# GpSimd memsets of 700 (500) elements once per two gathers, and 20 of 52 columns fetched on TensorE in four passes

## The diff under test

`NPE` and the column arguments go from 16 to 20 in four passes, so that GpSimd gathers 32 columns in place of 36 there. A memset stands before every second gather only, and is 128x700 in place of 128x300 (128x500 in the second attention pass, which still gathers 40 columns). With 5 groups of 4 columns to a chunk, an odd number, the double buffers of the relation pass are chosen by the group's place in two chunks.

```diff
-NPE = 16
+NPE = 20
 JP = J - NPE
 QC = 4
 NQ = NPE // QC
...
-PAUSE = 300
+PAUSE = 700
+SHORT_PAUSE = 500
+BURST = 2
...
-    def __init__(self, s, g, name="pause"):
-        self.g, self.cells, self.over = g, s.sb(name, [P, PAUSE]), s.sem(name + "_over")
+    def __init__(self, s, g, width=PAUSE):
+        self.g, self.cells, self.over = g, s.sb("pause", [P, width]), s.sem("pause_over")
...
         for j in range(self.cols):
-            self.pause.rest(pool, (turn * 2 + k) * self.cols + j, isinstance(turn, int) and turn == 0 and k == 0 and j == 0)
+            if j % BURST == 0:
+                self.pause.rest(pool, (turn * 2 + k) * (self.cols // BURST) + j // BURST,
+                                isinstance(turn, int) and turn == 0 and k == 0 and j == 0)
             self.gather_column(pool, table, k, j)
...
-        pause = Pause(s, g)
+        pause = Pause(s, g, SHORT_PAUSE if kinds else PAUSE)
...
                     for j in range(JG):
-                        pause.rest(pool, a.c * JG + j, fresh and a.k == 0 and j == 0)
+                        if j % BURST == 0:
+                            pause.rest(pool, a.c * (JG // BURST) + j // BURST, fresh and a.k == 0 and j == 0)
...
-                                 low_hot[q % 2][:, n, c * P:(c + 1) * P], short.column(part, n),
+                                 low_hot[at % 2][:, n, c * P:(c + 1) * P], short.column(part, n),
...
-            attention_pass(nc, g, "gat1_e", h1, FD, 16, [g.h[:, :, :], parts[:, :, 0:h1]], table1, g.expand["att1"],
+            attention_pass(nc, g, "gat1_e", h1, FD, 20, [g.h[:, :, :], parts[:, :, 0:h1]], table1, g.expand["att1"],
...
-        typed_attention_pass(nc, g, "typed_e", 16, [g.h[:, :, :], parts[:, :, 0:1]],
+        typed_attention_pass(nc, g, "typed_e", 20, [g.h[:, :, :], parts[:, :, 0:1]],
```

More of the change, by code:

```diff
@@ L1660, in build_low @@
                     for n in range(NLO):
-                        last = dve.tensor_scalar(low_hot[q % 2][:, n, :], low[k][:, q * QC * P:(q + 1) * QC * P],
+                        last = dve.tensor_scalar(low_hot[(k * NQ + q) % 2][:, n, :], low[k][:, q * QC * P:(q + 1) * QC * P],
                                                  g.low_f[:, n:n + 1], None, ALU.is_equal)
@@ L1669, in pick, with take @@
                     o.step(dve.tensor_tensor(picked[:, :, :, :],
-                                             found_ps[q % 2][:, :, 0:NHI * FD].rearrange("p c (f h) -> p c f h", h=NHI),
+                                             found_ps[(k * NQ + q) % 2][:, :, 0:NHI * FD].rearrange("p c (f h) -> p c f h", h=NHI),
                                              high_hot[k][:, q * QC:(q + 1) * QC, :].unsqueeze(2)
                                              .to_broadcast([P, QC, FD, NHI]), ALU.mult))
-                def take(o, G, q, fresh=False):
+                def take(o, G, at, fresh=False):
                     if not fresh:
                         dve.wait_ge(turned, G - 1)
-                    dve.tensor_reduce(h_row[q % 2][:, :].rearrange("p (c f) -> p c f", c=QC),
+                    dve.tensor_reduce(h_row[at % 2][:, :].rearrange("p (c f) -> p c f", c=QC),
                                       picked[:, :, :, :], AX.X, ALU.add)\
@@ L1756, in step @@
                         dve.wait_ge(dve_o, o.base + o.n)
-                        take(o, G - 1, q1, fresh=begin and at < 3)
+                        take(o, G - 1, at - 1, fresh=begin and at < 3)
                     if not (begin and at < 3):
@@ L1773, in drain @@
                     dve.wait_ge(dve_o, o.base + o.n)
-                    take(o, G - 1, NQ - 1)
+                    take(o, G - 1, 2 * NQ - 1)
                     gather_kinds(o, G - 3, 1, NQ - 3)
@@ L1807, in step @@
                             for part in range(3):
-                                last = pe.matmul(found_ps[q % 2][:, c, 0:NHI * FD],
-                                                 low_hot[q % 2][:, n, c * P:(c + 1) * P], short.column(part, n),
+                                last = pe.matmul(found_ps[at % 2][:, c, 0:NHI * FD],
+                                                 low_hot[at % 2][:, n, c * P:(c + 1) * P], short.column(part, n),
                                                  start=n == 0 and part == 0, stop=n == NLO - 1 and part == 2)
@@ L1812, in step, with turn_rows @@
                     if not (begin and at < 1):
-                        turn_rows(G - 1, (q - 1) % NQ, fresh=begin and at < 2)
+                        turn_rows(G - 1, at - 1, fresh=begin and at < 2)
                     if not (begin and at < 2):
-                        apply_kinds(G - 2, (q - 2) % NQ, fresh=begin and at < 3)
-                def turn_rows(G, q, fresh=False):
+                        apply_kinds(G - 2, at - 2, fresh=begin and at < 3)
+                def turn_rows(G, at, fresh=False):
                     pe.wait_ge(taken, G + 1)
@@ L1821, in turn_rows, with apply_kinds @@
                     pe.sem_inc(g.gate, 1)
-                    pe.transpose(turned_ps[0:QC * FD, :], h_row[q % 2][:, :], g.ident[:, :]).then_inc(turned, 1)
-                def apply_kinds(G, q, fresh=False):
+                    pe.transpose(turned_ps[0:QC * FD, :], h_row[at % 2][:, :], g.ident[:, :]).then_inc(turned, 1)
+                def apply_kinds(G, at, fresh=False):
                     pe.wait_ge(copied, G + 1)
@@ L1827, in apply_kinds @@
                         pe.wait_ge(weighed, G)
-                    pe.matmul(kinds_ps[:, :, :, :].rearrange("p c f r -> p (c f r)"), h_col[q % 2][:, :],
+                    pe.matmul(kinds_ps[:, :, :, :].rearrange("p c f r -> p (c f r)"), h_col[at % 2][:, :],
                               spread_w[:, :], start=True, stop=True).then_inc(kinds_ready, 1)
@@ L1843, in _ @@
                     turn(i)
-                turn_rows(G_END - 1, NQ - 1)
-                apply_kinds(G_END - 2, NQ - 2)
-                apply_kinds(G_END - 1, NQ - 1)
+                turn_rows(G_END - 1, 2 * NQ - 1)
+                apply_kinds(G_END - 2, 2 * NQ - 2)
+                apply_kinds(G_END - 1, 2 * NQ - 1)
                 pe.matmul(hist, none[:, :], none[:, 0:NT], start=False, stop=True).then_inc(counted, 1)
@@ L1850, in _, with copy_turned @@
             def _(act):
-                def copy_turned(G, q, fresh=False):
+                def copy_turned(G, at, fresh=False):
                     act.wait_ge(turned, G + 1)
@@ L1854, in copy_turned @@
                         act.wait_ge(kinds_ready, G - 1)
-                    act.copy(h_col[q % 2][:, :], turned_ps[0:QC * FD, :]).then_inc(copied, 1)
+                    act.copy(h_col[at % 2][:, :], turned_ps[0:QC * FD, :]).then_inc(copied, 1)
                 def turn(i, begin=False):
@@ L1864, in turn @@
                             if not (begin and at < 1):
-                                copy_turned(i * (2 * NQ) + at - 1, (q - 1) % NQ, fresh=begin and at < 3)
+                                copy_turned(i * (2 * NQ) + at - 1, at - 1, fresh=begin and at < 3)
                             if q == 2 and not (begin and k == 0):
@@ L1870, in _ @@
                     turn(i)
-                copy_turned(G_END - 1, NQ - 1)
+                copy_turned(G_END - 1, 2 * NQ - 1)
                 b.store_chunk(act, acc, NCH // 2 - 1, 1)
```

## The program it belongs to

```python
h = jnp.maximum(_layernorm(x, axis=-1), 0.0)
x = x + attention(h, edge_index, ...)        # two attention passes, 3 heads then 1
h = jnp.maximum(_layernorm(x, axis=-1), 0.0)
x = x + relation(h, ..., edge_type_8)        # two passes, 8 edge types
h = jnp.maximum(_layernorm(x, axis=-1), 0.0)
x = x + sheaf(h, edge_index, ...)            # one pass
h = jnp.maximum(_layernorm(x, axis=-1), 0.0)
x = x + typed(h, edge_attr_16, ..., edge_type_90)   # one pass, 90 edge types
# inside each layer, per edge: values = table[src]; then a segment_sum over dst
```

## Baseline

| | before |
|---|---|
| median of 3 runs | 28457.88 us |
| the profiled execution's own time | 28446.75 us |
| its span | 28445.0 us |
| mean granted TensorE clock | 0.874 of full |
| TensorE matmul busy | 21304.8 us (75%) |
| VectorE busy | 18288.4 us (64%) |
| GpSimd busy | 22750.9 us (80%) |

### One profiled run, no edit

The page is one execution under the profiler, slowest core; times in us unless marked ns, Lnnn a source line. Parts: engine busy times, 40 slices in busy tenths (PEclk is TensorE's granted clock), DMA queues, the critical chain, the costliest instruction groups (busy, mean ns, idle before and its releaser), DMA issues. The chain is left out here.

```text
span 28445.0 us, 506742 instructions
## 1 busy us (share of the span) xinstructions
PE 21304.8 (75%) x178820; PEld 17406.0 (61%) x178820; DVE 18288.4 (64%) x44065; ACT 1504.9 (5%) x3167; POOL 22750.9 (80%) x28244
## 2 busy tenths in 40 slices
PE   0677765888875878857777399999889987287785
PEld 0566653444434666646666288888888887077675
DVE  3677775555555777756666366766666666377775
ACT  0000000000000000000000011111111111100000
POOL 1888887888876888868888658888888888488887
PEclk9988887999986888878888699999999998599997
DMA  4222211111111111111111122222222222422221
GB/s 75 61 59 59 58 57 27 37 39 37 39 36 29 30 30 30 30 29 26 26 26 26 19 36 34 39 38 39 34 38 39 34 39 29 127 52 51 51 52 37
DMA packets 1690035, 1175.70 MB, mean 41 GB/s; under 512 B 1274042, under 2 KB 1532788, under 8 KB 1646932
## 3 DMA queue, kind: packets, MB, share of 16 engines
q0 software_dynamic: 902560, 190.41, 9.4%
q1 hardware_dynamic: 676340, 533.51, 7.1%
q10 hardware_dynamic: 110016, 437.07, 3.9%
HBM read 696.62 MB, written 462.67 MB: 41 GB/s over the span
## 5 line engine op out<-in xcount | busy, mean ns | idle before, releaser
L925 PE MATMUL gat_e_found<-gat_e_parts,gat_e_lowhot 128*128 128x266 bf16 (+1 forms) x36456 | 5747.8, 321 | 1539.2 <-DVE gat_e_rows L894 1380.5
L2078 POOL DMA_INDIRECT bysrc<-sheaf_e_toadd,sheaf_e_torow x3224 | 5180.2, 1607 | 1340.8 <-issue 752.6
L2317 PE MATMUL sheaf_e_found<-sheaf_e_parts,sheaf_e_lowhot 128*128 128x238 bf16 x46872 | 5312.0, 274 | 948.8 <-DVE sheaf_e_lowhot L2129 471.3
L925 PEld LDWEIGHTS gat_e_found<-gat_e_parts,gat_e_lowhot 128*128 128x128 bf16 x36456 | 3639.3, 100 | 3647.1 <-DVE gat_e_rows L894 1424.3
L2317 PEld LDWEIGHTS sheaf_e_found<-sheaf_e_parts,sheaf_e_lowhot 128*128 128x128 bf16 x46872 | 4711.4, 102 | 1395.9 <-issue 555.9
L1000 POOL DMA_INDIRECT gat_e_rows<-att_t,gat_e_index x4712 | 4589.4, 974 | 866.4 <-POOL gat_e_pause L706 772.1
L745 POOL DMA_INDIRECT rgcn_e_rows<-rel_t,rgcn_e_index x4464 | 4335.1, 971 | 806.2 <-POOL rgcn_e_pause L706 726.5
L1808 PEld LDWEIGHTS rgcn_e_found<-rgcn_e_parts,rgcn_e_lowhot 128*128 128x128 bf16 x41664 | 4145.3, 102 | 547.6 <-issue 402.5
L1808 PE MATMUL rgcn_e_found<-rgcn_e_parts,rgcn_e_lowhot 128*128 128x224 bf16 x41664 | 4399.1, 270 | 10.1 <-DVE rgcn_e_lowhot L1661 10.1
L2761 POOL DMA_INDIRECT typed_e_rows<-typed_t,typed_e_index x2232 | 2171.0, 973 | 402.8 <-POOL typed_e_pause L706 363.3
L925 PE MATMUL typed_e_found<-typed_e_parts,typed_e_lowhot 128*128 128x238 bf16 x20832 | 2388.7, 276 | 63.9 <-DVE typed_e_lowhot L869 63.9
(11 more groups left out here) (481 smaller groups left out, 24552.7 us busy)
## 6 DMA issues: line engine op xcount, KB each, us to landing
sheaf_e_allsrc<-src_d ACTq DMA_DIRECT2D x62, 1664.0 KB
sumsatt<-gat_e_sums ACTq DMA_DIRECT2D x62, 1404.0 KB
gat_e_rows<-att_t,gat_e_index POOLq DMA_INDIRECT x4712
typed_t<-typed_p_y SPq DMA_DIRECT2D x98, 765.0 KB
rgcn_e_rows<-rel_t,rgcn_e_index POOLq DMA_INDIRECT x4464
sheaf_e_low<-low_d SPq DMA_DIRECT2D x62, 1152.0 KB
sumsatt<-gat_e_sums ACTq DMA_DIRECT2D x62, 1092.0 KB
rgcn_e_low<-low_d SPq DMA_DIRECT2D x124, 512.0 KB
```

The source lines that it names most:

```text
L925: last = pe.matmul(self.found_ps[n % 2][:, c, 0:self.width * NHI], hot[:, k, col * P:(col + 1) * P], self.table.column(part, k), start=par ...
L2078: pool.indirect_dma_start(g.by_src[k][r], rows(to_row[k][:, j:j + 1]), to_add[k][:, j, 0:FD], None, compute_op=ALU.add).then_inc(summed[k] ...
L2317: last = pe.matmul(found_ps[n % 2][:, c, 0:W * NHI], hot[:, k, col * P:(col + 1) * P], short.column(part, k), start=part == 0 and k == 0, ...
```

## A guess before measuring

GpSimd bounds the kernel before, a mixed limit after; savings a chunk of 2.5 (first attention), 0.3 (second), 0 (first relation), 2 (second), 1 (typed), together 5.8 us, times 62 is 0.36 ms: 28120 us, range 27750 to 28520.

## On the chip

The kernel needs nearly the same time, 0.19% more.

The changed kernel takes 28508.06 us (median of 29 runs, 28475.29 to 28536.7) against 28456.59 us before (29 runs): a ratio of 1.0019, 95% interval 1.0013 to 1.0025. It is slower by 0.2%.

What follows compares the result with a forecast made beforehand.

Steps and rivals of the forecast that it cites:

- GpSimd sets the pace of all five passes before.: All five changed passes: GpSimd's chain of memset and gather sets the pace, one column costing it 1.48 us.
- A pair with 700 elements costs 3.14 us, so 20 columns need 51.8 us a chunk on GpSimd.: GpSimd's gather pairs: 3.14 us against 2.96, with a 0.78 us memset; four columns fewer save 3.0 us a chunk.
- The second attention pass gains 0.3 us a chunk.: Second attention pass, memset of 500 elements: a pair stays within 0.02 us, saving 0.3 us a chunk.
- TensorE (relation passes) and VectorE (typed pass) need about 49 and 50 us a chunk, so the typed pass saves 1 us and the first relation pass loses nothing.: Relation passes: TensorE about 49 us at full clock plus some 4 of stalls; typed pass: VectorE from 41 to about 50.
- The clock rises as TensorE's waits shrink.: TensorE's clock, 0.88 in the relation pass, should rise, since its waits of up to 8.5 us shrink.
- The way to 29150 us: Relation and typed passes: clock stays 0.88 to 0.91, stalls remain, TensorE needs about 59 us a chunk; slower had chance 0.16.
- The first attention pass saves 2.5 us a chunk.: First attention pass, going from 16 to 20 columns on TensorE: saves 2.5 us a chunk.

## Looking back

### Why the prediction was wrong

The forecast was 28120 us, from savings of 0.36 ms (its own sum, 5.8 us times 62 chunks, gives 28098); measured was 28508, 0.2% slower than before. That lies within the stated range of 27750 to 28520, but by luck: losses of 624 us met gains of 541, and neither stood in the sum like that.

The main cause of the outcome: with 20 columns TensorE and VectorE, no longer GpSimd, set the pace of the typed and first relation passes, by handing each group to the other; and there a memset of 700 elements holds up VectorE's one-hot instructions (up to 1.54 us for one that takes 0.34 alone). GpSimd, which had not waited for VectorE in these passes, waited 594 and some 380 us for it. The typed pass went from 3368 to 3684 us and the first relation pass from 3327 to 3451. The same kernel with a memset of 300 per two gathers took 27891.2 us, 617 less, of which 323 were in these two passes; they were still 60 and 57 us slower than before the change, which is what the hand-over costs without the wide memset. The changed kernel with VectorE's multiply and reduce for the edge types moved ahead of its building of one-hots, in the typed pass alone, took 28099.1 us, with that pass at 3275.

**GpSimd sets the pace of all five passes before.** Right. With 16 columns and only GpSimd's memsets changed, four of the passes took 34 to 49 us more and the fifth 193 less, with the same work on TensorE and VectorE.

**A pair with 700 elements costs 3.14 us, so 20 columns need 51.8 us a chunk on GpSimd.** Nearly right: the memset took 0.70 us rather than the estimated 0.78, a pair some 3.06. The second relation pass, where little else binds, came to 50.7 us a chunk: 176 us less for the pass, 2.8 a chunk, against 2 forecast.

**The second attention pass gains 0.3 us a chunk.** The term was mis-sized, in part for want of a mechanism: it gained 3.1 us, 194 us in all. The forecast took the bare column of 1.48 us from three rows, while 651 gathers in 1000 us make 1.54, and it priced nothing but gathers and memsets. Of the 3.1 us, 1.2 are GpSimd's waits for its own instructions, which went with the shorter loop (q14 moved 153 packets in this pass before and 8 after); the memset of 500 took 0.54 us.

**TensorE (relation passes) and VectorE (typed pass) need about 49 and 50 us a chunk, so the typed pass saves 1 us and the first relation pass loses nothing.** This is the step that failed. It set each engine's total against GpSimd's 51.8 and added 4 us of stalls. But work that two engines hand to each other in turn can take longer than the larger total. In the typed pass TensorE was busy for 88% and VectorE for 84% of a chunk of 59.4 us, and a group of 10.0 us of matmuls took 11.4 to 12.4 us. The trace before held the warning, for the same 1000 us of the typed pass as in the tables above (us, times, longest):

```profile
PE typed_e_kindp L2685 <- DVE typed_e_rows L2701: 206.1, 73, 10.0
```

TensorE waited 206.1 us for VectorE's `mapped` even with GpSimd as the limit, and the sum had no term for it. With VectorE's instructions in the other order the same wait fell to 5.1 us. In all the typed pass lost 5.1 us a chunk where 1 was to be saved, and the first relation pass 2.0 where none was forecast. The typed pass's loss has parts that overlap: the narrow memset took back 4.1 us a chunk, the other order 6.6, and a TensorE loop short enough not to be fetched anew 0.8. Of the first relation pass's 124 us the narrow memset took back 67; the rest was not taken apart.

**The clock rises as TensorE's waits shrink.** Right: it went from 0.91 to 0.97 in the typed pass, and from 0.88 to 0.93 and 0.99 in the relation passes. The way to 29150 us, with the clock down, was not taken; TensorE did need its 59 us in the typed pass, but for another reason.

**The sheaf pass is not in the sum.** It should have been: it lost 184 us, half the forecast gain, with its own source untouched. TensorE runs 4679 instructions in a turn there. In the seven profiles besides the one before, wherever q8, the queue of TensorE's instructions, moved 20.6 packets a turn the pass took 7789 to 7824 us, and wherever 19.7 or 19.8, 7630 to 7670. Moving the code alone by 128 instructions brought 154 of the 184 us back. The Trainium skill, "Runtime: NRT & Kernel Launch", section "Instruction fetch mechanics", says that instructions come in blocks of 16 KiB, which are 256 instructions, and that a taken branch to outside the window of two such pages waits for a fetch. The trace agrees in the size, q8's packets are 16384 bytes each; by an estimate from that page's figure, 4679 instructions lie in 19 or 20 blocks by where they begin.

**Outside the passes** the kernel gained 132 us that the sum did not have. With the columns alone this was 146 us and with the memsets alone a loss of 26, so it comes with the 20 columns; by what way was not isolated.

**The first attention pass saves 2.5 us a chunk.** It saved 0.6. A shorter TensorE loop brought 1.1 us there, and the narrow memset 0.6; the rest is open.

### What to carry to other kernels

- Before work is moved from the pacing engine to a pair of others, look at how these two hand over, and price one group of the hand-over, not each engine's total: an exchange hidden behind the slowest engine becomes the pace once that one is relieved. Reordering the consumer's instructions may then be worth more than the move itself, here 409 us.
- Idle-time filler on an engine is free only as long as no instruction on the critical path is held up by it. Here one part of the change alone was level and the other gained 48 us, and together they lost 0.2%, so a change of two parts should be measured in parts.
- When a loop grows or shrinks, look at the instruction queues of every pass, also of untouched ones behind it. Here 77 us of the second attention pass's gain came from there.
- What was not run: 16 columns with the memset of 300 per two gathers. How much of the 565 us that the narrow memset and the 20 columns gained over the kernel before needs the 20 columns is open.

### What the runs showed of the hardware

TensorE's loops of 1026, 1368, 1531 and 1560 instructions a turn were not fetched again (under 0.4 packets of q8 a turn), those of 1710, 1887 and 1950 were, whole, in every turn (8.8 to 9.9 packets). In the typed pass the head of a turn then stood still for 3.9 us, and with the code moved by 128 instructions twice, for 3.8 and 2.6 us. The Trainium skill, "Runtime: NRT & Kernel Launch", section "Instruction fetch mechanics", gives TensorE's buffer as 2048 instructions. If a loop needed only to fit it, none of these three would be fetched again; the measurement decides, and puts the bound between 1560 and 1710 for these loops. That length alone decides is not shown: GpSimd's loop of 166 instructions a turn was fetched anew in the first attention pass of the changed kernel (149 packets of q14) and not in the typed pass (7).

A gather straight behind another starts 0.30 us after its end, but a memset behind a gather starts at once and the gather behind it after 0.16: a memset of 300 elements between two gathers costs GpSimd 0.37 + 0.16 - 0.30 = 0.23 us, little more than half its length.
